# Three groups of fills behind the output projection, and context rows two quarters later

## The diff under test

The fills go from one group of two, behind the wait for all variances, to three groups: three fills directly behind the output projection, two behind the wait for the variances, and two behind the wait for the first tile of the block's input `xf`. They write bank 4 instead of bank 2. In the list of steps, the context rows of the first half move from slot 1 to slot 3, and the scaling of its RMS norm from slot 9 to slot 10.

```diff
-    WARM_NORM = 2
+    WARM_NORM = (3, 2, 2)
...
-        TAIL = (("context_rows", 1, 3), ("output_projection", 6, 4), ("residual", 6, 4), ("rms", 7, 5),
-                ("rms_root", 7, 5), ("rms_scale", 9, 6), ("h2_rows", 13, 9), ("h2_rest", 14, 10),
+        TAIL = (("context_rows", 3, 3), ("output_projection", 6, 4), ("residual", 6, 4), ("rms", 7, 5),
+                ("rms_root", 7, 5), ("rms_scale", 10, 6), ("h2_rows", 13, 9), ("h2_rest", 14, 10),
...
                 pe.matmul(dst, oT[:, tt * P:(tt + 1) * P], w_out_sb[:, :], start=True, stop=True, skip_group_check=True).then_inc(s_ao, 1)
+            keep_warm(WARM_NORM[0], bank(4), oT[:, :])
             pe.wait_ge(s_var2, NT)
-            keep_warm(WARM_NORM, bank(2), oT[:, :])
+            keep_warm(WARM_NORM[1], bank(4), oT[:, :])
+            pe.wait_ge(s_xf, 1)
+            keep_warm(WARM_NORM[2], bank(4), oT[:, :])
             for tt in range(NT):
                 pe.wait_ge(s_xr, tt + 1)
```

## What the kernel has to compute

```python
# x: (8, 512, 128), per sequence; c gives six modulation rows sa, ca, ga, sb, cb, gb
h = _layernorm(x) * (1 + ca) + sa
x = x + ga * gated_delta_attention(h, Wqkv, Wg, bg, Wb, bb, Wout)   # 16 heads of 8, scan over 512 steps
h = _layernorm(x) * (1 + cb) + sb
x = x + gb * ffn_block(h, ...)

# ffn_block
h = rmsnorm(X, norm1_w); q, k, v = h @ wq, h @ wk, h @ wv
attn = softmax(q k^T * scale); ctx = attn @ v
X = X + ctx @ wo
h2 = rmsnorm(X, norm2_w)
logits = h2 @ router_w        # top 2 of 8 experts
moe = swiglu(h2, shared) + sum over experts of swiglu(h2, expert) * combine
return X + moe
```

## Baseline

| | |
|---|---|
| median of three runs | 218.73 us (216.72 to 218.87) |
| profiled execution | 217.91 us |
| span of its slowest core, core 5 | 216.1 us (cores: 211.7 to 216.1) |
| TensorE matmuls busy | 182.4 us, 84% |
| VectorE busy | 163.1 us, 75% |
| ScalarE busy | 113.5 us, 53% |
| GpSimd busy | 137.6 us, 64% |
| chain of work that ended last | TensorE 42%, VectorE 29%, GpSimd 16%, issue 6%, ScalarE 5% |

### Profiler output for the unedited kernel

One profiled execution on the slowest core, in us unless ns is written; L12 is line 12 of the kernel. 1 busy time (PEld: TensorE's weight loads), 2 busy tenths in 40 slices (PEclk: granted clock), 3 DMA queues, 4 the chain that ended last, 5 costly groups with the idle time before them and its releaser, 6 DMA issues.

```text
span 216.1 us, 4700 instructions; the slowest of 8 cores (211.7 to 216.1 us)
## 1 busy us (share of the span) xinstructions
PE 182.4 (84%) x1727; PEld 121.6 (56%) x1727; DVE 163.1 (75%) x364; ACT 113.5 (53%) x230; POOL 137.6 (64%) x226
## 2 busy tenths in 40 slices
PE   6987696999999776875899998989789697799993
PEld 6855441445899762332234343434249696699981
DVE  7556898999958758389678888688945888937990
ACT  4575097111111433441678888788695653535760
POOL 7845979996995000031567877586782678656991
PEclk9999999999999996599589999999999999679999
DMA  3600000000000004007721122201206100015001
GB/s 81 142 3 6 6 0 2 0 0 3 0 0 3 0 0 146 3 2 140 148 76 23 53 76 73 74 12 64 76 5 159 35 3 0 0 49 151 0 3 49
DMA packets 9862, 8.99 MB, mean 42 GB/s; under 512 B 1360, under 2 KB 8432, under 8 KB 9840
## 3 DMA queue, kind: packets, MB, share of 16 engines
q1 hardware_dynamic: 9552, 8.56, 16.0%
q10 hardware_dynamic: 288, 0.13, 0.4%
HBM read 6.84 MB, written 0.28 MB: 33 GB/s over the span
## 4 chain that ended last, share of the span: by engine, by line
PE 42%; DVE 29%; POOL 16%; issue 6%; ACT 5%; POOLq 0%; DVEq 0%; ACTq 0%
DVE negm L1217 10%; POOL act_lo L728 7%; PE psum L1502 6%; PE psum L1606 4%; POOL rojections_then_products L668 4%; PE psum L1647 4%; PE psum L1375 3%; PE psum L1396 3%; PE psum L1475 2%; PE psum L1676 2%; POOL tb L648 2%; PE psum L1678 2%; PE psum L1677 2%; PE psum L1575 2%; DVE psum L1080 2%
## 5 line engine op out<-in xcount | busy, mean ns | idle before, releaser
L1217 DVE TENSOR_REDUCE negm<-psum 128x1 f32<-128x512 f32 x64 | 40.8, 685 | 10.3 <-PE psum L1606 9.6
L728 POOL TENSOR_TENSOR act_lo<-parts,act_hi 128x256 fp32r<-128x256 f32 x36 | 29.5, 848 | 12.6 <-ACT act_hi L960 12.6
L911 ACT ACTIVATE ex<-psum 128x1024 f32<-128x1024 f32 x32 | 31.9, 1020 | 4.9 <-PE psum L1632 4.8
L1676 PE MATMUL psum<-h_hi,w_hi 128*128 128x256 f32 x72 | 22.2, 308 | 3.0 <-DVE parts L1319 3.0
L1606 PE MATMUL psum<-ks,qs 64*128 64x512 bf16 x64 | 22.8, 408 | 1.5 <-DVE negm L1217 0.8
L960 ACT ACTIVATE act_hi<-parts 128x256 fp32r<-128x256 f32 x36 | 15.0, 416 | 16.2 <-DVE parts L1326 15.9
L1319 DVE TENSOR_TENSOR parts<-psum,ex 128x256 f32<-128x256 f32 x36 | 15.0, 418 | 10.4 <-ACT ex L949 10.2
L1647 PE MATMUL psum<-ex,v_ext 128*32 128x256 f32 x256 | 21.2, 404 | 1.8 <-ACT ex L911 1.7
L1678 PE MATMUL psum<-h_lo,w_hi 128*128 128x256 f32 x72 | 21.0, 292 | 0.0
L1677 PE MATMUL psum<-h_hi,w_lo 128*128 128x256 f32 x72 | 21.0, 292 | 0.0
L723 POOL TENSOR_TENSOR w_lo<-w_raw,w_hi 128x384 fp32r<-128x384 f32 x18 | 17.9, 997 | 0.5 <-ACT w_hi L926 0.5
(11 more groups left out here) (284 smaller groups left out, 452.4 us busy)
## 6 DMA issues: line engine op xcount, KB each, us to landing
w_raw<-w_experts SPq DMA_DIRECT2D x9, 384.0 KB, 3.1
cb_first<-combine_rows SPq DMA_DIRECT2D x8, 128.0 KB, 3.4
ex<-combine_rows SPq DMA_DIRECT2D x8, 128.0 KB, 3.5
qs<-parts SPq DMA_DIRECT2D x6, 128.0 KB, 3.4
ks<-parts SPq DMA_DIRECT2D x6, 128.0 KB, 3.8
x_tok<-x SPq DMA_DIRECT2D x1, 256.0 KB, 3.1
wmod_sb<-wmod SPq DMA_DIRECT2D x1, 256.0 KB, 3.1
w_attn_sb<-w_attn SPq DMA_DIRECT2D x1, 256.0 KB, 3.5
```

The source lines that it names most:

```text
L728: pool.tensor_tensor(act_lo[:, u % NA, :], hid[:, u % NH, :], act_hi[:, u % NA, :], ALU.subtract).then_inc(s_alo, 1)
L911: act.activation(ex[:, n % NX], psum[:, 3 + 2 * (n % 2):5 + 2 * (n % 2), :], ACT.Exp, scale=SCALE).then_inc(s_ex, 1)
L1217: dve.tensor_reduce(negm[:, w % 2, i // 2, i % 2:i % 2 + 1], ring_bank(u), AX, ALU.max, negate=True).then_inc(s_rel_dve, 1)
L1676: pe.matmul(dst, w_hi[:, e, columns], rhs_hi, start=start, stop=False, skip_group_check=True)
```

## Measured

Run time went down by 1.1%.

| | before | after |
|---|---|---|
| median of five runs | 218.73 us (216.72 to 218.87) | 215.35 us (215.28 to 216.00) |
| ratio after to before | | 0.9889, 95% interval 0.9857 to 0.9922 |
| span of the slowest core in the profile | 216.1 us (core 5) | 213.6 us (core 6) |
| mean of the eight core spans in the profile | 213.8 us | 212.1 us |
| mean granted clock of a core | 0.942 to 0.970 | 0.959 to 0.983 |

The kernel became faster by 1.1%. The two medians alone would say 1.5%; the five times of before lie in two clusters, around 216.9 and 218.8 us, and over the 35 runs of before that came with four of the experiments its median was 217.66 us. The ratio with its interval is the number to keep. Ratios and means of spans leave out the executions in which the cores of one die ran over 1% longer at a lower clock; medians hold all.

What follows compares the result with a forecast made beforehand. The prediction took the norm on VectorE and ScalarE to set the time between the output projection and the second block's Q, K and V projections. Its sum was 218.7 - 0.4 (fills) - 0.4 (context rows) = 217.9 us, range 215.3 to 220.3.

Steps and rivals of the forecast that it cites:

- what bounds the stage: Between output projection and second block's Q, K, V projections: VectorE and ScalarE's norm sets the time; TensorE idles 2.15 us.
- that the fills end 0.45 us behind the start of the transposes: Behind the output projection: seven fills take about 6.6 us at full clock, from 81.1 us to 87.7 us.
- that core 0 moves to about 215 us and takes over as the slowest: Norm's stage: core 0 enters at 0.50 clock, its fills end about 2 us late, moving it from 213.2 us.
- 0.4 us of gain from the fills: Norm's stage: about 2 us net on core 5, but only 0.4 us counted, with core 0 becoming slowest.
- I count 0.4 us: Later context rows: nearly all of TensorE's 0.8 us wait goes, some returns through ScalarE's later copy; 0.4 us gain.
- The case for slower: Norm's stage: fills meet half clock on a core without slack, delaying transposes over 2 us; 221.0 us in total.

## Review

### Why the prediction was right in its direction and too small

The change made the kernel 1.1% faster, 215.35 us against 218.73 us by the medians, ratio 0.9889 (0.9857 to 0.9922). The forecast was 217.9 us, a gain of 0.4%, with a range of 215.3 to 220.3 us that holds the result by 0.05 us. That is luck: single times of the changed kernel alone differ by more. It gave 0.49 to no change beyond 1% and 0.30 to faster by over 1%, where the ratio lies; the interval reaches to both sides of that line.

**The main cause.** The gain has two parts of about the same size, and the fills are the first. They keep TensorE at work from the output projection to the transposes, and the clock stays at 1.00 on every core through the norm. In the three kernels with all seven fills and nothing added ahead of them (the changed one, the fills alone, and the changed one with the scaling put back) all 24 profiled cores stayed at 1.00 from 79 to 94 us and took 13.38 to 13.63 us for the stage, from the output projection to the first placement of Q and K. With the two old fills every one of 16 profiled cores was at half clock for a part of the stage: three had come into it so, the others lost the clock in the gap behind the projection or within 0.4 us of its end. Six of the 16 took 15.18 to 15.20 us, the other ten 13.38 to 13.78 us: the loss costs a core up to 1.8 us or nearly nothing, by when the clock comes back. With the fills alone the kernel took 216.71 us against 217.66 us, ratio 0.9947 (0.9922 to 0.9971), and the mean core span (the mean of all eight spans over the runs) fell by 1.04 us. The stage shows 0.7 us of that (14.15 us in the mean of those 16 cores, 13.44 us in the mean of the 24); where the rest lies is not shown. The fills also write another PSUM bank than before, which no run tests by itself. The Trainium skill, "TensorE: Matmul & The Clock Gate", Part 1, describes a gate with two levels that follows how busy the array has lately been. The traces agree: Q and K took 1.96 us or 3.75 us, by the level.

**The other cause.** The later context rows gave the rest. With the two moves in the list alone the kernel took 217.12 us against 217.66 us, ratio 0.9973 (0.9946 to 1.0), and the mean core span fell by 0.81 us. Since 1.04 and 0.81 us add up to 1.85 us and both together gave 1.99 us, the two parts hardly touch each other. Which of them is the larger is not settled: the mean core spans of the two kernels differ by 0.23 us, with a 95% interval of about 0.3 us to either side, and the intervals of the two ratios overlap.

**Right: what bounds the stage.** The forecast said that the norm's chain on VectorE and ScalarE sets the time between the output projection and the transposes, and that the clock falls in TensorE's gap. The transposes start 7.3 us behind the projection with two fills and with seven, and on the six cores of the kernel before that came in at full clock it fell in that gap or just behind it, on none of the changed kernel.

**Wrong: that the fills end 0.45 us behind the start of the transposes.** The forecast halved the 1.89 us of a fill at half clock and laid seven of these behind the projection. Seven fills took 6.17 us at full clock, 0.88 us each, and their first record begins before the projection's last one ends. They end 0.15 us before the transposes start, which wait for the scaled rows as before. The cost was zero. The saving was a little smaller than forecast too: 2.4 us were to go from the start of the transposes on, and the stage of the slowest core went from 15.19 to 13.60 us, 1.6 us.

**Wrong, and the step that kept the sum small: that core 0 moves to about 215 us and takes over as the slowest.** The forecast took the half clock that core 0 had at 79 us as a fixed trait of it, and charged it about 2 us for fills at half clock. The step does not give its own 0.4 us either: with core 0 at 215 us the slowest core would have come down from 216.1 us by 1.1 us, and core 1, which came in at half clock too and took 214.5 us, would by the same 2 us have ended at 216.5 us and left no gain. The mechanism exists: with five more copies ahead of the projection, which put the clock down just before or in it, seven cores took 14.25 to 14.64 us for the stage and one took 16.00 us, where the two cores of the kernel before that came in at half clock took 13.55 and 13.78 us. So a core paid 0.5 to 1.1 us, and one of eight over 2 us, as forecast. With the first three fills left out the clock was down, and the four others took up to 6.74 us; on one core they took 6.55 us and held the transposes back to 88.36 us, with the rows there at about 86 us. But in the 24 profiled cores with all seven fills no core came into the stage so. Of 32 profiled cores of kernels with other fills (the old two, the first group alone, the last two groups) six did. The code ahead of the stage is the same in all of them, so this is no effect that the runs can tie to the fills, and whether it is chance stays open. The Trainium skill says in the same Part 1 that one kernel can show different numbers of slow matmuls from run to run, and here the cores that kept half clock the longest were 2 and 5 in the profile of the kernel before, and 0, 1, 3 and 6 in that of the moves in the list alone, two kernels with the same code up to the end of the stage. The term "0.4 us of gain from the fills" should have been about 1 us.

**Mis-sized: "I count 0.4 us" for the context rows.** Half of the stall's 0.8 us was written off to the copy on ScalarE that now stands behind an exponential and a weight copy. The copy does come later, 0.7 us behind the start of the rows' transposes, but nobody waits for it: the row maximum behind it waits 0.29 us instead of 1.23 us, and the projection follows 1.99 us behind the context rows instead of 3.56 us. All of the 0.8 us stayed: 0.81 us in the mean core span, and 0.5 to 0.7 us in the profiles from the first placement to the last row maximum of the attention (59.07 us before, 58.54 us in the changed kernel, 58.36 us with the moves alone).

**The case for slower.** It needed a core without slack that meets the fills at half clock. None of the eight profiled cores of the changed kernel did. Its other four runs were not profiled, and none was slower than 216.00 us.

**Open.** The slowest core's last part, from the first expert product to the end, went from 56.33 to 54.60 us, a little more than the stage gave it (15.19 to 13.60 us). The clock there, at 180 to 192 us, was down on five cores before and on two after, but on seven with the fills alone and on none with the scaling put back. In the mean of eight cores this part took 55.66 us before and 55.15 us after. No run isolates it, and it is not put down to the change.

### What to carry to other kernels

A gap of TensorE costs what its clock loses in the work behind it, so fill the whole stretch from the last real matmul to the next, in groups that are released by the waits of the chain they bridge: with three fills for the first gap alone and the same list of steps the mean core span was 0.9 us longer than with the two old fills (214.20 against 213.31 us). Count the fills at full clock against the chain that they hide behind, and know that fills hold back the real work once the clock is down (without the first three, the other four took 5.11 to 6.74 us and the transposes started 0.9 to 2.6 us later; the mean core span stayed as with the two old fills, 213.27 against 213.31 us). When a part of the time depends on which core loses its clock, compare the means of all core spans beside the slowest core: there the two parts of this change added up to within 0.14 us.

### What was not expected of the hardware

The clock's way back differs a lot between cores with the same work. In the kernel before, two cores got it back only at about 92 us, with gaps of 0.25 and 0.67 us between fills, transposes and projections, while four others with nearly the same timeline had it back at 85 to 86 us. The stage took 15.20 us on the first and 13.4 to 13.6 us on the others. And with 3.85 us idle ahead of the projection one core needed until 90 us to get back, the seven others only until 85 to 87 us, all under unbroken work.
